# An empty half-iteration between a layer norm's normalisation and its transposes

## The edit

`ln_d` is put one half-iteration later behind `ln_c`, in every layer norm; every later step of the same chain moves with it. No instruction is added or removed.

```diff
         yield [("ln_b", l, r, g, x)]
         stat.done(x)
         yield [("ln_c", l, r, g, x, j, before)]
+        yield []
         yield []
         if r != 2:
             ln.done(j)
         yield [("ln_d", l, r, g, j)]
```

## The program it belongs to

```python
def step(t, p):                       # six times
    tn = _ln(t, norm_g, norm_b)                       # layer norm r = 0
    t = _mha(tn, tn, skv, sq, sow, sob, tgt_mask) + t # 16 heads of 64, 256 x 256 scores
    tn = _ln(t, norm_g, norm_b)                       # layer norm r = 1
    t = _mha(src, tn, ckv, cq, cow, cob, src_mask) + t # 64 context tokens
    tn = _ln(t, pg, pb)                               # layer norm r = 2
    return t + (relu(tn @ w1 + b1) @ w2 + b2), None
```

## The kernel as it stood

| what | value |
|---|---|
| median time of 3 (lowest, highest) | 3085.56 us (3081.92, 3095.29) |
| the profiled execution: its time, its span | 3095.29 us, 3093.5 us |
| granted TensorE clock, mean | 0.958 of full |
| TensorE busy (matmul) | 2860.9 us, 92% |
| VectorE busy | 2278.4 us, 74% |
| ScalarE busy | 1926.2 us, 62% |
| GpSimd busy | 1238.7 us, 40% |
| chain that ended last | PE 60%, DVE 26%, ACT 10%, POOL 2% |

### Its profile

The page is one execution under the profiler, slowest core; times in us unless marked ns, Lnnn a source line. Parts: engine busy times, 40 slices in busy tenths (PEclk is TensorE's granted clock), DMA queues, the critical chain, the costliest instruction groups (busy, mean ns, idle before and its releaser), DMA issues.

```text
span 3093.5 us, 56871 instructions
## 1 busy us (share of the span) xinstructions
PE 2860.9 (92%) x20986; PEld 2187.3 (71%) x20986; DVE 2278.4 (74%) x6947; ACT 1926.2 (62%) x5401; POOL 1238.7 (40%) x1083
## 2 busy tenths in 40 slices
PE   5689899999999999999999999999999999999996
PEld 3567677777777777777777777777777777777764
DVE  4677877777777777777777777777777777778775
ACT  3255666666666666666666666666666666666652
POOL 4333444443344443344453343453343453343331
PEclk7889999999999999999999999999999999999998
DMA  2000000000000000000000000000000000000000
GB/s 89 14 1 21 1 29 1 1 28 2 9 22 1 1 28 2 9 22 1 1 28 2 9 22 1 1 28 2 9 22 1 1 28 2 13 3 5 1 4 7
DMA packets 18868, 37.17 MB, mean 12 GB/s; under 512 B 2016, under 2 KB 9056, under 8 KB 18464
## 3 DMA queue, kind: packets, MB, share of 16 engines
q1 hardware_dynamic: 18592, 33.53, 3.3%
HBM read 32.47 MB, written 1.05 MB: 11 GB/s over the span
## 4 chain that ended last, share of the span: by engine, by line
PE 60%; DVE 26%; ACT 10%; POOL 2%; issue 1%; DVEq 0%; POOLq 0%
PE ps L854 8%; PE ps L836 8%; ACT work L1116 6%; PE ps L824 6%; PE ps L586 5%; PE ps L729 5%; DVE work L1435 5%; PE ps L588 4%; PE ps L587 4%; PE ps L868 4%; PE ps L893 3%; PE ps L902 3%; PE ps L719 3%; DVE qk_lo L1414 2%; DVE cmx L1278 2%; DVE csum L1290 2%
## 5 line engine op out<-in xcount | busy, mean ns | idle before, releaser
L1611 POOL TENSOR_TENSOR work<-work,rden 128x512 f32<-128x512 f32 x768 | 784.0, 1041 | 1210.1 <-DVE rden L1441 1210.1
L1116 ACT ACTIVATE work<-work,nmx 128x256 f32<-128x256 f32 x1536 | 761.9, 497 | 666.9 <-DVE nmx L1435 666.7
L1435 DVE CUSTOM_DVE_ANT_0 work<-ps,maskb,rowscale 128x256 f32<-128x256 f32 x1536 | 646.6, 477 | 47.7 <-PE ps L824 46.0
L836 PE MATMUL ps<-ident,work 128*128 128x128 f32 x3072 | 434.0, 286 | 32.7 <-DVE pt L1445 31.0
L854 PE MATMUL ps<-pt,V 128*64 128x256 f32 x3072 | 430.8, 403 | 0.0
L1414 DVE TENSOR_TENSOR qk_lo<-ps,qk_hi 128x512 fp32r<-128x512 f32 x384 | 256.6, 688 | 216.2 <-ACT qk_hi L1102 216.0
L836 PEld LDWEIGHTS ps<-ident,work 128*128 128x128 f32 x3072 | 356.1, 146 | 71.9 <-DVE pt L1445 34.6
L1116 ACT ACTIVATION_READ_ACCUMULATOR work<-work,nmx 128x1 f32 x1536 | 287.7, 187 | 0.0
L1574 POOL TENSOR_TENSOR cwork<-cwork,crec 128x1024 f32<-128x1024 f32 x106 | 201.6, 1902 | 197.5 <-DVE crec L1292 197.2
L854 PEld LDWEIGHTS ps<-pt,V 128*64 128x64 f32 x3072 | 191.7, 140 | 109.1 <-issue 13.2
L1445 DVE COPY pt<-ps 128x512 f32<-128x512 f32 x384 | 257.9, 672 | 13.8 <-PE ps L836 10.1
(11 more groups left out here) (220 smaller groups left out, 5565.7 us busy)
## 6 DMA issues: line engine op xcount, KB each, us to landing
wo<-in_wo SPq DMA_DIRECT2D x12, 256.0 KB, 2.6
stage<-in_cqT SPq DMA_DIRECT2D x6, 512.0 KB, 3.5
stage<-in_co SPq DMA_DIRECT2D x6, 512.0 KB, 6.0
w<-in_w SPq DMA_DIRECT2D x12, 256.0 KB, 2.8
stage<-in_wq SPq DMA_DIRECT2D x5, 512.0 KB, 5.0
stage<-in_wk SPq DMA_DIRECT2D x5, 512.0 KB, 5.8
stage<-in_wv SPq DMA_DIRECT2D x5, 512.0 KB, 7.0
wo<-in_mask SPq DMA_DIRECT2D x8, 256.0 KB, 2.7
```

Source lines behind the costliest of these rows:

```text
L836: m = pe.transpose(ps[:, 256 * kt + 128 * a:256 * kt + 128 * a + 128], P4[:, a, h, 128 * kt:128 * kt + 128], ident[:, :])
L1116: e = act.activation(P4[:, a, h, :], P4[:, a, h, :], ACT.Exp, bias=nmx[:, x, c:c + 1], scale=-1.0, accum_out=den[:, x, c:c + 1])
L1435: k = dve.tensor_tensor_reduce(P4[:, a, h, :], ps[:, 256 * a:256 * a + 256], maskb[:, n, :], rowscale[:, n:n + 1], BIG, ALU.add, ALU.min, ...
L1611: pool.tensor_tensor(P4[:, a, :, :], P4[:, a, :, :], r, ALU.mult).then_inc(up("pool_nm", l, u, a), 1)
```

## Expected

TensorE was taken to bound the layers. 50 us of waits saved, 25 given back and 20 of clock gained made 45 us less, 3040 us, 8 times in 10 between 2985 and 3085.

## Measured

New time over old: 1.0155, so slower.

The change made the kernel slower: 3135.98 us (median of 4 runs) against 3087.9 us, a ratio of 1.0155 with a 95% interval of 1.0129 to 1.0181. The wait that it aims at did go, and others took more than its place. These are TensorE's waits after it, whole span (waiter <- releaser: us in total, times, longest us); every line number is one higher than before.

A forecast was written before the change was run, and what follows sets the result against it.

The forecast's parts named there:

- The bound: In the layers, TensorE was claimed to be the limit, busy for 385.03 of 400 us against VectorE's 300.13.
- The wait that is aimed at: At the layer norms' transposes, about 50 of TensorE's 58.3 us of waiting for normalised tiles were to go.
- The return: At the units' transposes and score matmuls, waits for VectorE were to grow; 25 us given back, new chain alignment included.
- the first term of the sum: At the layer norms' transposes, the saving of about 50 us from TensorE's 58.3 us of waits for normalised tiles.
- The alignment: Where the shifted chains meet other steps, a cost was allowed for within the 25 us given back, not priced separately.
- The clock: Over the layers, some 3%, about 80 us, is lost to clock dips after idle TensorE; 20 us counted as saved.
- The tail: At the kernel's end, the longer chains' empty half-iterations were to hold nothing, so no cost.
- The way to slower: Shifted chain steps meet others worse, cross attention's 28.9 us GpSimd wait more than doubles, clock dips: 3115 us; slower, 0.12.

## Afterwards

### Why the prediction was wrong

The prediction was 3040 us, 45 us faster; the kernel took 3135.98 us, 48 us slower. In what follows r = 0, 1 and 2 are the norms ahead of self attention, cross attention and the feed-forward part.

**The bound.** TensorE was taken to bound the layers, which held: it is busy by 8 or 9 tenths in 37 of the profile's 40 slices before (not 38), in all eleven kernels its busy time less the lost clock stayed within 2711 to 2739 us, and the spans followed its idle time and its clock.

**The wait that is aimed at.** TensorE's wait for a norm's normalised tiles was to lose about 50 of its 58.3 us. It lost 51.2. This term was right.

**The return.** The prediction gave back 25 us, for VectorE's unchanged queue and the chains' new alignment together. This is the step that failed. With the transposes of r = 0 and 2 alone moved and every other step in its old place, 51.4 of the 58.3 us went, 57.9 came back under two other names (44.4 at the transposes of the weights, which wait for VectorE's copy, and 13.5 for a PSUM bank that VectorE has to empty), and the kernel took 3090.4 us, ratio 1.0008 (0.9998 to 1.0019). So the first term of the sum was worth nothing by itself, and what decides is how the change moves the chains.

**The alignment, and the main cause.** The new alignment was a part of those 25 us, and all three norms were treated as one. None of the 43 waits for normalised tiles was an r = 1 norm's: counted in the trace of before, 23 (38.7 us) belong to r = 2 and 20 (19.6 us) to r = 0. The empty half-iteration in the r = 1 norm has nothing to cover and moves the most: cross attention, the r = 2 norm, the feed-forward part and the r = 0 norm. The main cause of the loss is this delay behind the r = 1 norm. Without it the same change takes 3029.15 us, 1.9% faster than before; with it 3135.98 us, a difference of 107 us. Between these two TensorE's waits in iterations 8 to 10 of the slots, where the r = 0 norm meets cross attention, go from 17.9 to 78.6 us, and the lost clock of the whole span from 75.7 to 150.4. By itself it costs 15 us (3102.96 us), as much as an empty half-iteration that takes no norm apart but stands at the same place (3102.39 us).

**The clock.** 20 us were booked as saved, because the granted clock fell to half its full level, 1.2 of 2.4 GHz, behind such a wait. The mean clock fell from 0.958 to 0.952, and the loss grew from 129.9 to 150.4 us: new waits draw the same dips. The link was right and its sign came with the wrong sum. Its size hangs on which waits they are: with the r = 0 and r = 2 parts alone idle time fell by 20.5 us and lost clock by 54.2, while with the transposes alone idle time rose by 14.6 and lost clock fell by 15.7. The Trainium skill, page "TensorE: Matmul & The Clock Gate", section "HAM oscillation — how this bites in real kernels", tells of a kernel in which a wait for data in each step of a loop lowers the clock again every time, and it prices the low clock at half of the time spent at it. The trace of the whole change agrees on the repetition, with shorter waits: from 0.5 to 2.5 us behind the start of the score matmuls that waited 1.62 to 1.65 us for `C_lo` (VectorE's low part of the folded cross-attention matrix), in 13 slots, the granted clock was 0.50 to 0.61 each time.

**The tail.** The longer chains were to cost nothing at the end. From the last unit's scores to the end are 103.0 us before and 102.6 after: right.

**The way to slower.** It was named with 3115 us and 12%: later steps meet the next chain and the units worse, the wait for GpSimd's scaling of cross attention's weights more than doubles (28.9 to 67.5 us) and the clock dips. That is what the trace shows, but the wait for GpSimd does not carry the loss: with a value product moved in front of it the wait fell from 3.0 to 0.2 us a time, and the kernel was no faster (3151.4 us).

**What stays open.** The two parts of the change measure -59 us (r = 0 and 2) and +15 us (r = 1) by themselves and +48 together. The runs say which step turns, and not by which wait. Without the r = 1 delay, moving the transposes of r = 0 and 2 costs 2 us and moving the feed-forward part and the r = 0 norm as well gains 61. With the r = 1 delay the first costs 24 us (3102.96 to 3127.39 us) and the second a further 9, which is not clear of noise. Of the 92 us that do not add, 70 are thus the gain of the second step that is lost, and 22 the first step's new cost. In the trace the loss lies in iterations 5 to 10 of each slot. The scores' wait for `C_lo`, the wait for GpSimd and VectorE's slow small steps were each taken away, and the time stayed within 0.5% of the whole change or rose. That leaves the joint position of the r = 0 norm and cross attention against the foreground, which is argued from the order and the windows and not shown; no run moves them back together with the r = 1 delay kept. Nor were the r = 0 and the r = 2 norm delayed one without the other.

### What to carry to other kernels

In a software pipeline in which the bounding engine meets another one's results all the time, the sum of one wait is no estimate of what covering it brings: the next meeting can collect it, as it did here with 57.9 us for 51.4. Before a delay is put into a helper that several stages call, count the waits of each caller; the one that never waits only pushes its followers to other places. Try such shifts one caller at a time and in combination, since they do not add: here -59 and +15 us made +48.

### What the runs showed of the hardware

Small VectorE operations can cost six times their time beside GpSimd. A step on 128x4 float32 values takes 0.16 or 0.17 us while GpSimd stands idle (three of them from 1406.17 us on, with the r = 0 and 2 parts alone) and up to 0.97 us beside GpSimd's multiplications. With the whole change, at 1454.70, 1455.20 and 1456.20 us three of them end at 1455.16, 1456.17 and 1457.17 us, and GpSimd's three instructions end at 1455.15 us and, its pair of 1.02 us each, about 1456.13 and 1457.15 us. The Trainium skill, page "SBUF — State Buffer", section "Who interferes with whom", states that VectorE and GpSimd share a pair of ports which the first one holds for its whole instruction, and that an operation with two SBUF inputs or in a two-port mode contends; these ends, one by one at the ends of GpSimd's instructions, agree with it. It did not decide the time here: with three of the four steps left out of the r = 0 norms, the whole change took 3131.53 us in place of 3135.98.

The clock of a TensorE that is 92% busy is worth as much as its waits: over eleven kernels that do the same TensorE work, the mean granted clock lay between 0.946 and 0.975, which is 170 and 76 us of the span. The waits before the dips are short: behind the one of 1.64 us that ended at 1420.74 us the granted clock fell to 0.50, and a pair of score matmuls took 0.47 us that takes 0.28 at full clock. Not every such wait has a dip behind it: the one of 1.68 us that ended at 1411.41 us left the clock at 1.00 up to 1420 us.
